# Attention plus gated network on eight cores: an order for the load stage taken from a clock in the plan, queries projected one chunk ahead, a fourth weight buffer

### What is the reference?

```python
xn = layernorm(x)                                   # x: (8, 4096, 1024)
k, q, v = split(xn @ W_kqv.T, 3)                    # 16 heads of 64
score = q @ k.T / 32 + slope[h] * (pos_k - pos_q)   # ALiBi, no mask
s = softmax(score) @ v
gf = sigmoid(net3(mean(xn, axis=1)))                # 1024-512-256-1, gelu
out = xn
for _ in range(3):
    tf = sigmoid(net4(out))                         # 1024-1024-512-256-1, gelu
    out = out + (0.1 + ar * (0.7 * gf + 0.3 * tf - 0.5) * 2) * twist(out)
return x + s * silu(out)
```

### Which lines change?

The load stage is no longer written by hand: the plan lists its tasks with a duration and what each needs, lets a small clock run over the five engines and the DMA, and sorts the lists of PE, ACT and DVE by the start times. All eight chunks of pair 3 are now scored there, and of pair 4 only K, V and the first Q are projected there. Every later Q is projected one chunk ahead, during its own pair's scores, into one ring of six chunks; the two full-length Q buffers are gone, a fourth weight buffer takes part of their room, and weight loads are issued in another order. ACT runs one small exponential at its start, and some buffers of the gated network lie elsewhere. The amount of projection, score and value work is the same.

```diff
-NXT, NXN, NPB, NST, NWP, NQR = 6, 8, 4, 3, 3, 4
+NXT, NXN, NPB, NST, NWP, NQR = 6, 8, 4, 3, 4, 6
 NORM_ACT = 4
 WORDER = [3, 4, 5, 2, 0, 6, 1, 7]
-WSLOT = {3: 0, 4: 1, 5: 2, 2: 0, 0: 1, 6: 2, 1: 0, 7: 1}
+WSLOT = {3: 0, 4: 1, 5: 2, 2: 0, 0: 1, 6: 3, 1: 0, 7: 2}
 SMALL = (0, 1, 2)
...
-    def rounds(self, descs, units):
-        todo = self.flat(units)
+    def rounds(self, descs, todo):
         n = (len(descs) + 1) // 2
+        need = {}
+        for i, d in enumerate(descs):
+            need.setdefault(("Q", d[0], d[1]), i // 2 - 2)
+            for c in CH:
+                for u in self.k_units(d[0], c):
+                    need.setdefault(u, i // 2 - 2)
+        due = [0] * n
+        for i, item in enumerate(todo):
+            r = max(0, min(n - 1, need.get(item[1], n - 1)))
+            due[r] = max(due[r], i + 1)
         done = 0
         for r in range(n):
             for d in descs[2 * r:2 * r + 2]:
-                self.score(d, self.turn % 3)
+                self.act.append(("E", self.score(d, self.turn % 3)))
                 self.turn += 1
-            want = len(todo) * (r + 1) // n
+            want = max(len(todo) * (r + 1) // n, max(due[:r + 1]))
             self.values(len(self.groups) - 4, todo[done:want])
-            done = want
+            done = max(done, want)
+
+    def load_tasks(self, units, descs):
+
+        task = {}
+
+        def add(name, engine, us, rank, *after):
+            task[name] = (engine, us, rank, [a for a in after if a is not None])
+
+        last = None
+        for li in range(NT):
+            add(("x", li), "DMA", 1.8, 0, last, ("normed", li - NXT) if li >= NXT else None)
+            last = ("x", li)
+            if li in (3, 13):
+                add(("w", 3 if li == 3 else 4), "DMA", 8.0, 0, last)
+                last = ("w", 3 if li == 3 else 4)
+        prev = None
+        for li in range(NT):
+            s = li // 2
+            add(("stats", li), "DVE", 1.4, 3, ("x", li), ("stats", li - 1) if li else None,
+                ("aggr", s - 2) if s >= 2 else None)
+            if li % 2:
+                add(("aggr", s), "DVE", 0.6, 2, ("stats", li), ("rstd", s - 2) if s >= 2 else None)
+                add(("rstd", s), "POOL", 1.9, 0, ("aggr", s), ("normed", li - 2) if li >= 2 + NORM_ACT else None)
+        bank = []
+        for li in range(NT):
+            k = li // 4
+            on_act = li < NORM_ACT
+            add(("normed", li), "ACT" if on_act else "POOL", 1.2, 0, ("rstd", li // 2),
+                ("normed", li - 1) if li else None, ("T", li - NXN) if li >= NXN else None,
+                ("G", (li - NXN) // 4) if li >= NXN else None)
+            free = bank[-2] if len(bank) >= 2 else None
+            add(("T", li), "PE", 0.5, 1, ("normed", li), free, prev)
+            add(("T out", li), "ACT", 1.0, 0, ("T", li), ("T out", li - 1) if li else None)
+            bank.append(("T out", li))
+            prev = ("T", li)
+            if li % 4 == 3:
+                add(("G", k), "PE", 1.0, 3, prev, bank[-2])
+                add(("G out", k), "DVE", 0.3, 2, ("G", k))
+                bank.append(("G out", k))
+                prev = ("G", k)
+        part = None
+        for n, u in enumerate(units):
+            size = self.parts(u)
+            for i in range(size):
+                add(("U", u, i, size), "PE", 0.45, 4, part, ("T out", 4 * CH.index(u[2]) + 3), ("w", u[1]),
+                    ("U out", units[n - 1]) if n and i == 0 else None)
+                part = ("U", u, i, size)
+            add(("U out", u), "DVE", 0.75, 1, part)
+        job = -1
+        for g, (p, c, half, blocks, is_first, is_last) in enumerate(descs):
+            job += is_first
+            keys = [("U out", u) for cc in CH for u in self.k_units(p, cc)]
+            add(("S", g), "PE", 0.35, 2, ("S", g - 1) if g else None, ("E", g - 2) if g >= 2 else None,
+                ("U out", ("Q", p, c)), *keys)
+            add(("E", g), "ACT", 0.92, 1, ("S", g), ("E", g - 1) if g else None, ("AV", g - NPB) if g >= NPB else None)
+            add(("AV", g), "PE", 0.4, 2, ("E", g), ("AV", g - 1) if g else None,
+                ("A", job - 1) if is_first and job else None)
+            if is_last:
+                add(("A", job), "DVE", 0.45, 0, ("AV", g))
+                if half == 1:
+                    add(("O", (p, c)), "DVE", 1.2, 4, ("A", job))
+        return task
+
+    def in_time(self, task):
+
+        free = {"DMA": 6.0, "DVE": 0.0, "ACT": 3.0, "PE": 0.0, "POOL": 0.0}
+        end, left, out = {}, dict(task), []
+        while left:
+            best = None
+            for name, (engine, us, rank, after) in left.items():
+                if all(a in end for a in after):
+                    key = (max([free[engine]] + [end[a] + 0.15 for a in after]), rank)
+                    if best is None or key < best[0]:
+                        best = (key, name)
+            (start, _), name = best
+            engine, us = left.pop(name)[:2]
+            end[name] = start + us
+            free[engine] = end[name]
+            out.append((start, engine, name))
+        return out
 
...
     def build(self):
+        units = []
         for k in range(NC):
+            if k < NC:
+                units += self.k_units(3, CH[k]) + [("Q", 3, CH[k])]
+            if k >= 3:
+                units += self.k_units(4, CH[k - 3])
+        units.append(("Q", 4, CH[0]))
+        descs = [d for c in CH for d in self.step_groups(3, c)]
+        order = self.in_time(self.load_tasks(units, descs))
+        for start, engine, name in sorted(order, key=lambda x: x[0]):
+            kind = name[0]
+            if kind == "S":
+                self.score(descs[name[1]], name[1] % 2)
+            elif engine == "PE":
+                self.pe.append(name)
+                self.n_av += kind == "AV"
+                if kind == "U" and name[2] == name[3] - 1:
+                    self.note(name[1])
+            elif kind == "normed" and engine == "ACT":
+                self.act.append(("N", name[1]))
+            elif engine == "ACT":
+                self.act.append((kind[0], name[1]))
+            elif engine == "DVE":
+                self.dve.append((kind.split(" out")[0], name[1]))
         self.turn = 2
+        kv = [[u for c in CH for u in self.k_units(p, c)] for p in range(NP)]
 
         descs, fill = [], []
+        for i, c in enumerate(CH):
+            descs += self.step_groups(4, c)
+            if i + 1 < NC:
+                fill.append(("Q", 4, CH[i + 1]))
+            fill += kv[5][2 * i:2 * i + 2]
+            if i == 5:
+                fill += kv[2]
+        self.rounds(descs, self.flat(fill + [("Q", 5, CH[0]), ("Q", 2, CH[0])]))
+
+        descs, fill = [], kv[0] + [("Q", 0, CH[0])]
         for i, c in enumerate(CH):
             for p in (5, 2, 0):
                 descs += self.step_groups(p, c)
             if i + 1 < NC:
+                fill += [("Q", p, CH[i + 1]) for p in (5, 2, 0)]
+            fill += kv[6][2 * i:2 * i + 2]
+        self.rounds(descs, self.flat(fill + [("Q", 6, CH[0])]))
+
+        descs, fill = [], kv[1] + [("Q", 1, CH[0])]
         for i, c in enumerate(CH):
             for p in (6, 1):
                 descs += self.step_groups(p, c)
             if i + 1 < NC:
+                fill += [("Q", p, CH[i + 1]) for p in (6, 1)]
+            fill += kv[7][2 * i:2 * i + 2]
+        self.rounds(descs, self.flat(fill + [("Q", 7, CH[0])]))
 
         descs = [d for c in CH for d in self.step_groups(7, c)]
+        self.rounds(descs, self.flat([("Q", 7, c) for c in CH[1:]]))
         self.values(len(self.groups) - 1)
...
     def q_at(p, c):
-        if p in SMALL:
-            return QR[P.qring.index(("Q", p, c)) % NQR]
-        return QT[PAR[p]][:, c * 512:(c + 1) * 512]
+        return QR[P.qring.index(("Q", p, c)) % NQR]
...
+        GP.wait_ge(sX[1], 16)
         weights(3)
         GP.wait_ge(sConst, 32)
...
-            if s == 1:
+            if s == 6:
                 weights(4)
...
-        GP.wait_ge(tU, P.pair_units[3] + 1)
-        weights(2)
         GP.wait_ge(tT, NT)
         GP.wait_ge(tG, NC)
+        weights(6)
         GP.dma_start(out=W1[:], in_=w1_h[:]).then_inc(sWF, 16)
...
-        GP.wait_ge(tU, P.pair_units[4] + 1)
-        weights(0)
+        GP.wait_ge(tU, P.pair_units[3] + 1)
+        weights(2)
         GP.wait_ge(tAV, P.pair_last[3] + 1)
         denominators(5)
         denominators(1)
-        GP.wait_ge(tU, P.pair_units[5] + 1)
-        weights(6)
+        GP.wait_ge(tU, P.pair_units[4] + 1)
+        weights(0)
         GP.wait_ge(tAV, P.pair_last[4] + 1)
         denominators(6)
         GP.wait_ge(tU, P.pair_units[2] + 1)
         weights(1)
-        GP.wait_ge(tU, P.pair_units[0] + 1)
+        GP.wait_ge(tU, P.pair_units[5] + 1)
         weights(7)
...
+        SE.wait_ge(gInit, 1)
+        SE.activation(out=thg[:], in_=pw[:, 4:5], func=AF.Exp)
...
-            if n == 0:
-                SE.wait_ge(vO, NSTEP)
```

(66 more changed lines are left out.)

### Where does the old version spend its time?

One profiled execution on the slowest core, in us unless ns is written; L12 is line 12 of the kernel. 1 busy time (PEld: TensorE's weight loads), 2 busy tenths in 40 slices (PEclk: granted clock), 3 DMA queues, 4 the chain that ended last, 5 costly groups with the idle time before them and its releaser, 6 DMA issues.

```text
span 1636.4 us, 48424 instructions; the slowest of 8 cores (1628.2 to 1636.4 us)
## 1 busy us (share of the span) xinstructions
PE 1387.0 (85%) x18298; PEld 951.5 (58%) x18298; DVE 676.0 (41%) x1094; ACT 1336.0 (82%) x1965; POOL 245.0 (15%) x429
## 2 busy tenths in 40 slices
PE   2796897898999989999997777779999999999951
PEld 1453555555555555555554444447888888888731
DVE  2454222222222231212221000002489999999976
ACT  2185776898999989999999999995778888888852
POOL 3333100000000000000000000000243443425340
PEclk9998999999999999999999999999999999999985
DMA  8423640100100310000000000001022433333243
GB/s 207 125 91 97 105 88 15 41 15 21 34 22 21 58 36 21 15 15 20 23 15 15 15 8 9 15 9 59 1 79 80 131 101 117 117 117 118 88 131 117
DMA packets 55181, 98.71 MB, mean 60 GB/s; under 512 B 3632, under 2 KB 36656, under 8 KB 54576
## 3 DMA queue, kind: packets, MB, share of 16 engines
q1 hardware_dynamic: 52800, 84.47, 16.7%
q0 software_dynamic: 2160, 11.14, 4.3%
HBM read 73.18 MB, written 33.55 MB: 65 GB/s over the span
## 4 chain that ended last, share of the span: by engine, by line
PE 55%; ACT 13%; DVE 12%; issue 9%; DVEq 8%; DMA 2%; POOL 0%; ACTq 0%; SPq 0%; POOLq 0%
PE PS L692 16%; PE PS L708 14%; ACT PB L880 9%; PE PS L675 9%; PE PS L746 5%; PE PS L732 5%; PE PS L667 4%; DVEq L1197 2%; DVE AVS L1118 2%; DMA XT<-x 2%; DVEq L1223 1%; DVE TY L1235 1%; ACT TY L983 1%; DVEq L1234 1%; PE PS L758 1%
## 5 line engine op out<-in xcount | busy, mean ns | idle before, releaser
L880 ACT ACTIVATE PB<-PS 128x1024 bf16<-128x1024 f32 (+2 forms) x1024 | 912.9, 1101 | 95.8 <-PE PS L692 82.3
L692 PE MATMUL PS<-QT,KT 64*128 64x256 bf16 x3632 | 342.3, 274 | 65.0 <-ACT PB L880 57.4
L708 PE MATMUL PS<-VB,PB 128*128 128x66 bf16 x7264 | 322.7, 194 | 23.5 <-DVE AVS L1118 22.3
L708 PEld LDWEIGHTS PS<-VB,PB 128*128 128x128 bf16 x7264 | 257.7, 98 | 143.0 <-issue 140.7
L692 PEld LDWEIGHTS PS<-QT,KT 64*128 64x128 bf16 x3632 | 137.0, 94 | 239.3 <-issue 212.6
L675 PE MATMUL PS<-XB,WP 128*128 128x512 bf16 (+2 forms) x800 | 224.1, 379 | 25.7 <-DVE VB L1112 14.7
L1118 DVE COPY AVS<-PS 128x264 f32<-128x264 f32 x128 | 55.1, 431 | 402.0 <-PE PS L708 400.8
L746 PE MATMUL PS<-H,W 128*128 128x256 bf16 x1536 | 189.3, 279 | 21.0 <-ACT H L925 19.8
L732 PE MATMUL PS<-XB,W 128*128 128x256 bf16 x1536 | 204.5, 272 | 0.0
L746 PEld LDWEIGHTS PS<-H,W 128*128 128x128 bf16 x1536 | 150.9, 100 | 49.2 <-issue 26.6
L732 PEld LDWEIGHTS PS<-XB,W 128*128 128x128 bf16 x1536 | 148.9, 98 | 16.9
(11 more groups left out here) (112 smaller groups left out, 1372.8 us busy)
## 6 DMA issues: line engine op xcount, KB each, us to landing
XT<-x SPq DMA_DIRECT2D x32, 512.0 KB, 5.1
s_s<-SST SPq DMA_DIRECT2D x64, 256.0 KB, 2.2
XF<-x SPq DMA_DIRECT2D x32, 512.0 KB, 4.4
SF<-s_s SPq DMA_DIRECT2D x32, 512.0 KB, 5.5
out<-Y SPq DMA_DIRECT2D x32, 512.0 KB, 6.3
WP<-wp POOLq DMA_DIRECT2D x8, 768.0 KB, 10.0
W<-w POOLq DMA_DIRECT2D x1, 2048.0 KB, 23.2
W<-w POOLq DMA_DIRECT2D x1, 1024.0 KB, 29.2
```

The lines of the kernel that those rows point to most:

```text
L692: i = TE.matmul(PS[:, 1024 * P.slot[g] + 256 * b:1024 * P.slot[g] + 256 * (b + 1)], k_at(p, nt, nt + 1)[hh * 64:(hh + 1) * 64, :], q[hh * ...
L708: i = TE.matmul(BANK[6][:, (2 * j + hh) * VW:(2 * j + hh + 1) * VW], PB[g % NPB][:, b * 256 + j * 128:b * 256 + (j + 1) * 128], v_at(p, nt ...
L880: SE.activation(out=PB[g % NPB][:, 256 * lo:256 * hi], in_=PS[:, 1024 * P.slot[g] + 256 * lo:1024 * P.slot[g] + 256 * hi], func=AF.Exp, bi ...
```

### What were the times without the change?

| what | value |
|---|---|
| profiled execution, its own time | 1637.9 us |
| span of its slowest core (others 1628.2 up) | 1636.4 us |
| PE busy | 1387.0 us, 85% |
| ACT busy | 1336.0 us, 82% |
| DVE busy | 676.0 us, 41% |
| POOL busy | 245.0 us, 15% |
| exponentials (PB<-PS on ACT) | 1024, 912.9 us busy, first start 83.7 us, last start 1108.1 us |
| PE busy in tenths, 40 slices | 2796897898999989999999997777779999999951 |
| ACT busy in tenths, 40 slices | 2185776898999989999999999995778888888852 |

### What did the forecast say?

Early, projections filling PE were taken as the bound; late, ACT's exponentials. An orderly load stage (25 us) and departing Q units (about 12 us) gave 37 us less: 1600 us, range 1583 to 1621.

### Did it help?

The kernel needs nearly the same time, 0.41% less.

The changed kernel took 1628.21 us (median of 5 runs) against 1635.04 us for the kernel before (5 runs beside it): ratio 0.9959, 95% interval 0.9944 to 0.9973. It is faster, by about 7 us and not by 37. In some runs one die shows a lower clock and takes some per cent longer; ratios compare the other runs alone, while a median time may count one of these. The profiled execution's span is 1626.4 us, on core 1 as before.

A forecast was written before the change was run, and what follows sets the result against it.

The forecast's parts named there:

- the starting point: End of pair 3 in the kernel before, estimated at about 187 us from the fading of POOL.
- The sum: Pair 3's end moves from about 187 to near 150 us, later stages unchanged: 37 us less, 1600 us.
- The first term: Load stage: ordering by start times saves 25 us, half of the 50 us projections lose behind DVE copies.
- The second term: Load stage: seven Q units of pair 4 leave it, about 12 us of the shifted 15 us of PE work.
- the later attention I leave at its length: Stages after pair 3: the attention there keeps its length, so time saved early reaches the end.
- The way to slower that was named: Store behind loads and PE's fixed order stall lists by 12 us several times, Q copies hold bank 7: 1645 us; slower 0.05.
- the range: Whole kernel: predicted time between 1583 and 1621 us around 1600 us.

### Why was the prediction wrong: the load order gave little by itself, and the ring cost time later?

**The direction and the load stage's kind of gain were right, and the starting point by luck.** Forecast was a faster kernel, because a load stage ordered by start times would feed the statistics earlier and end the loads earlier. POOL's last normalizing instruction starts at 99.1 us instead of 162.8 us. The sum began with the end of pair 3 at 187 us, and on the slowest core it was 186.8; but that was read from POOL's fading after 180 us, and POOL had ended its normalizing by 164 us and after 176 us mostly issued loads of weights.

**The first term, 25 us from an orderly load stage, was mis-sized; by itself the order was worth 2.5 us at most.** The prediction took half of the 50 us that projections wait behind copies of DVE in the first 330 us. The step that failed was from fewer such waits to an earlier end of pair 3. In the changed kernel these waits did fall, from 50.5 to 29.9 us, but scores and values came to wait for 16.2 us instead of 1.0. With the clock's order alone, Q projected as before, the waits of projections fell only to 44.2 us, those of scores and values rose to 12.3 us, and nothing was won: pair 3 ended at 184.3 us on the slowest core instead of 186.8 (182.5 instead of 182.9 by the medians of the eight cores), and the kernel took 1637.49 us, ratio 1.0029. What sets the end of pair 3 in the changed kernel stays open. With some 9 us (an estimate) of matmuls of pair 4's K and V left out it ended no earlier, 163.5 us by the medians of both. A store that took 31 us behind other loads cost 4.4 us on the slowest core and 1.3 us by the medians.

**The second term, 12 us from seven Q units leaving the stage, was about right, and was paid back.** With the hand-written order and Q one chunk ahead, pair 3 ended at 176.3 us, 10.5 us earlier (7.0 by the medians), but the kernel took 1635.99 us, ratio 1.0014. Both parts together came to 18.1 us (19.4 by the medians), more than 2.5 and 10.5 added: once Q had left the stage, the clock's order was worth 7.6 us (12.4 by the medians). But it is not the 37 us of the sum.

**The step that decided the rest was "the later attention I leave at its length".** From the end of pair 3 to the last result the kernel before took 923.3 us; with Q one chunk ahead it took 933.4 us in the hand-written order and 933.3 us in the clock's (921.2, 929.4 and 931.9 by the medians). That is the main cause of the small outcome that the runs show: 18.1 us were won by the end of pair 3 and 10.0 us given back, so 8.1 us were left at the last result (1102.0 against 1110.1 us). Of the 29 us by which the sum was too high, 19 lie in the load stage, whose limit stays open, and 10 behind it. Most of what was given back went in the stage of pairs 5, 2 and 0, which grew by 8.1 us; it holds three small units more than before, and the stage of pair 4, which lost them, is 1.5 us shorter. In the stage of pairs 5, 2 and 0 PE's waits for the copies that empty the projection bank doubled, from 7.8 to 15.4 us.

**What gave most of it back is the place of the copies in DVE's list.** A unit's copy stood behind the three instructions of a step's output. At one such place the copy began 1.65 us after the half step's result was read, and PE stood for 2.37 us; with the copy ahead of the output these were 0.50 and 1.23 us. The Trainium skill, Perfetto Trace Analysis, section Tensor Engine Instruction, calls DVE a strict FIFO; the trace agrees, since PE had issued the unit's last part at 483.83 us and DVE yet copied it at 485.75 us, after the whole output. With nothing altered but this order the changed kernel fell to 1610.16 us, ratio to before 0.9855, its stage of pairs 5, 2 and 0 from 281.2 to 271.9 us and the waits for Q copies from 14.2 to 4.3 us. The same exchange in the kernel before gave 1626.12 us, ratio 0.9964, so part of these waits was there before the change. Behind pair 3 it saved 16.3 us with the ring (933.3 to 917.0) and 9.0 us without (923.3 to 914.3). So 7.3 of the 10.0 us are the ring's share of these waits, and 2.7 us remain with the exchange in both; by the medians of the cores it is 5.9 of 10.7 us, and 4.8 us remain. About 2.5 us of what remains is in pair 7 (236.0 against 233.5 us), to which the last Q units were moved; the rest is not settled.

**TensorE's granted clock fell at the same place.** Around it the granted clock was 0.83 and 0.84 in the mean of 10 us each, after PE had stood, and with the copy first it stayed at 1.00, the upper of the two levels; a pair of matmuls took 1.01 us at the one and 0.59 us at the other. The Trainium skill, TensorE: Matmul & The Clock Gate, section What's actually happening, says that the gate follows how busy PE has lately been; the trace agrees, with these numbers. Over the whole stage of pairs 5, 2 and 0 the mean granted clock was 0.98, with the copy first 1.00, and in the kernel before 0.99, so the clock can account for about 1% of that stage, some 3 of the 8.1 us at most (an estimate).

**The way to slower that was named had the right parts at the wrong price.** It held that Q copies bound to late deadlines would hold bank 7, and that the store was unknown to the clock in the plan. Both are there, at 7.3 us and at most 4.4 us, and not at the 45 us that 1645 us would have asked. The chance of slower was not wrong to be small; the range failed because it took every later stage as fixed: without the 10.0 us given back, 1628.2 us would have been 1618.2, inside it.

### What carries over to other kernels?

A lead won early is only a lead: write down the same result's time in both traces at the end of every stage, and the place where it is lost shows at once. Do it on every core: here the end of pair 3 differed by 10 us between the cores of one execution, more than some of the effects that were looked for. When work is moved into a later stage, look there at what its helper instructions stand behind in an in-order list; here the order of two neighbours on DVE, an engine busy for 42% of the time, was worth some 17 us in the changed kernel and 6 us in the one before. Waits that vanish in one place are not yet time saved: by 330 us the changed kernel had cut projections' waits by 20.6 us, while the waits of scores and values had grown by 15.2 us.

### What was not expected of the hardware?

A store of 256 KB that lands in 2.2 us on the median took 31.2 us while the weights were loading:

```profile
DMA to landing us min/median/max: 2.2/2.8/31.2
```

(this row is of the stores of the first 330 us, whose own median is 2.8 us). The two stores behind it took 30.9 and 22.5 us. With the weights issued later the store at the same place took 7.9 us, and one beside the loads in their new place 26.1 us. The chain of waits drew it at full length, 31.17 us, but DVE stood only 2.87 us for it, and pair 3 ended 4.4 us earlier without the loads on the slowest core, 1.3 us by the medians of the eight: a transfer on the chain runs beside work that was there anyway.
